# Turning batch 0's router scores on TensorE from a tile in the rounded float format, filled by a DMA

**Trace summary.** One profiled execution on the slowest core, in us unless ns is written; L12 is line 12 of the kernel. 1 busy time (PEld: TensorE's weight loads), 2 busy tenths in 40 slices (PEclk: granted clock), 3 DMA queues, 4 the chain that ended last, 5 costly groups with the idle time before them and its releaser, 6 DMA issues.

```text
span 296.5 us, 6302 instructions
## 1 busy us (share of the span) xinstructions
PE 286.2 (97%) x1942; PEld 260.9 (88%) x1942; DVE 223.2 (75%) x697; ACT 211.9 (71%) x582; POOL 144.1 (49%) x202
## 2 busy tenths in 40 slices
PE   6999999999999999999999999999999999999991
PEld 3887999999999999999999999999999999999991
DVE  2688777777777777777888788988778877498684
ACT  3588777777777777777777777777788777763632
POOL 3647533333333348655555755556556512184011
PEclk9999999999999999999999999999999999999998
DMA  6492111111111111111011111111110000000003
GB/s 188 115 308 67 45 32 36 34 33 35 35 35 35 35 36 33 40 35 39 32 28 36 32 37 35 36 38 35 39 36 20 19 21 0 2 1 0 2 21 121
DMA packets 17738, 13.42 MB, mean 45 GB/s; under 512 B 1433, under 2 KB 17458, under 8 KB 17714
## 3 DMA queue, kind: packets, MB, share of 16 engines
q1 hardware_dynamic: 17714, 13.13, 14.9%
HBM read 12.07 MB, written 1.05 MB: 44 GB/s over the span
## 4 chain that ended last, share of the span: by engine, by line
PE 88%; DVE 6%; ACT 2%; issue 1%; SPq 1%; DMA 1%; POOLq 0%; DVEq 0%; ACTq 0%
PE bank L363 17%; PE bank L365 17%; PE bank L364 16%; PE bank L462 11%; PE ps_out L363 6%; PE ps_out L365 6%; PE ps_out L364 6%; PE bank L512 2%; PE bank L442 2%; DMA bias_rows<-in_L_ffn_b 1%; DVE x L1047 1%; ACT squared L833 1%; PE bank L551 1%; DVE sel L1055 1%; PE bank L553 1%
## 5 line engine op out<-in xcount | busy, mean ns | idle before, releaser
L720 ACT ACTIVATE probs<-probs,negmax 128x512 f32<-128x512 f32 (+3 forms) x128 | 72.6, 575 | 7.0 <-DVE negmax L886 5.6
L1201 POOL TENSOR_TENSOR wd_hi<-wd_raw,zero 128x256 fp32r<-128x256 f32 x32 | 24.7, 772 | 94.0 <-DVE probs L943 88.4
L727 ACT CAST pT_hi<-bank 128x512 fp32r<-128x512 f32 (+2 forms) x96 | 43.5, 488 | 33.0 <-PE bank L462 33.0
L893 DVE TENSOR_TENSOR pT_lo<-bank,pT_hi 128x512 fp32r<-128x512 f32 (+2 forms) x96 | 53.0, 553 | 10.7 <-ACT pT_hi L727 10.6
L886 DVE CUSTOM_DVE_ANT_0 probs<-bank,mask_row 128x512 f32<-128x512 f32 (+3 forms) x128 | 59.2, 482 | 0.6 <-PE bank L365 0.6
L462 PE MATMUL bank<-ident,probs 128*128 128x128 f32 x320 | 45.3, 272 | 0.0
L462 PEld LDWEIGHTS bank<-ident,probs 128*128 128x128 f32 x320 | 38.5, 140 | 5.3 <-issue 0.2
L363 PE MATMUL ps_out<-wp_hi,yT_hi 128*128 128x256 f32 x128 | 38.6, 301 | 0.1
L363 PE MATMUL bank<-kT_hi,qT_hi 128*128 128x512 f32 (+2 forms) x96 | 37.7, 393 | 0.2 <-DVE qT_lo L840 0.2
L903 DVE TENSOR_TENSOR yT_lo<-bank,yT_hi 128x512 fp32r<-128x512 f32 x32 | 22.1, 691 | 19.0 <-PE bank L365 12.7
L365 PE MATMUL ps_out<-wp_hi,yT_lo 128*128 128x256 f32 x128 | 36.2, 283 | 0.0
(11 more groups left out here) (149 smaller groups left out, 741.8 us busy)
## 6 DMA issues: line engine op xcount, KB each, us to landing
wd_raw<-in_L_attn_W_d SPq DMA_DIRECT2D x32, 128.0 KB, 2.2
wp_raw<-in_L_attn_W_proj SPq DMA_DIRECT2D x32, 128.0 KB, 2.1
wf_raw<-in_L_ffn_w SPq DMA_DIRECT2D x2, 1024.0 KB, 7.2
x_nat<-in_L_attn_x SPq DMA_DIRECT2D x4, 256.0 KB, 3.3
out<-x SPq DMA_DIRECT2D x3, 256.0 KB, 2.2
out<-x SPq DMA_DIRECT2D x2, 128.0 KB, 1.9
wlat_raw<-in_L_attn_W_lat SPq DMA_DIRECT2D x1, 128.0 KB, 3.7
bproj_all<-in_L_attn_b_proj SPq DMA_DIRECT2D x1, 128.0 KB, 3.5
```

The costliest lines, as they stand in the source:

```text
L720: act.activation(p_tile(s, j), p_tile(s, j), ACT.Exp, bias=negmax[:, s, j:j + 1], scale=-1.0, accum_out=sums[:, s, j:j + 1]).then_inc(exp_ ...
L727: act.copy(pT_hi[:, turns[n][3]], turns[n][2]).then_inc(pt_hi_done, 1)
L893: dve.tensor_tensor(pT_lo[:, dst], src, pT_hi[:, dst].bitcast(F32), ALU.subtract).then_inc(pt_lo_done, 1)
L1201: pool.tensor_tensor(hi, src, nothing, ALU.add).then_inc(hi_done, 1)
```

**Old kernel.**

| what | value |
|---|---|
| time, median of 3 runs | 297.97 us (297.77 to 298.22) |
| the profiled execution's own time | 298.18 us |
| its span in the trace | 296.5 us |
| PE (TensorE matmul) busy | 286.2 us, 97% |
| DVE (VectorE) busy | 223.2 us, 75% |
| ACT (ScalarE) busy | 211.9 us, 71% |
| mean granted TensorE clock | 0.997 of full speed |
| share of PE in the chain of work that ended last | 88% |

**Task.**

```python
x = _layernorm(x + _L0_attn_ref(x, ...))          # x: (2, 512, 256)
x = _layernorm(x + _L0_ffn_ref(x, ...))

def _L0_ffn_ref(hidden_states, router_weight, router_bias, w1, b1, w2, b2):
    K = int(0.5 * s)
    scores = jnp.einsum('bsd,d->bs', hidden_states, router_weight) + router_bias[0]
    top_scores, indices = jax.lax.top_k(scores, K)
    weights = jax.nn.sigmoid(top_scores)
    selected = jnp.take_along_axis(hidden_states, indices[:, :, None], axis=1)
    h = jax.nn.gelu(jnp.einsum('bkd,df->bkf', selected, w1) + b1)
    processed = jnp.einsum('bkf,fd->bkd', h, w2) + b2
    weighted = processed * weights[:, :, None]
    ...                                            # scattered back by addition
```

**Patch.** A new tile `score_words` (128 x 4, `F32R`) is filled from batch 0's columns of `score` by a DMA on SyncE's queue, with the tile seen as plain `F32` so that the words are copied unchanged. TensorE waits for this DMA instead of for VectorE, and for the constants, and turns the columns of `score_words` against `ident_r` (the identity in `F32R`) into the bank seen as `F32R`. Batch 1's turn stays as it was. In the period's list of SyncE the DMA stands behind the period's two weight loads.

```diff
+        score_words = sb("score_words", [P, TILES], F32R)
...
+        score_moved = sem("score_moved")
...
                 if at.live(0) and at.fixed >= 1:
                     load_wp(at.p, at.place(0), at.head(0))
+                if at.fixed == AT_TURN:
+                    sp.wait_ge(score_done[0], 1)
+                    sp.dma_start(score_words[:, :].bitcast(F32), score[:, 0, :]).then_inc(score_moved, 16)
...
             def turn_scores(b, dst):
-                pe.wait_ge(score_done[b], 1)
+                if b:
+                    pe.wait_ge(score_done[b], 1)
+                else:
+                    pe.wait_ge(score_moved, 16)
+                    pe.wait_ge(consts, CONSTS)
                 for j in range(TILES):
-                    last = pe.transpose(dst[:, j * P:(j + 1) * P], score[:, b, j:j + 1].to_broadcast([P, P]), ident[:, :])
+                    if b:
+                        last = pe.transpose(dst[:, j * P:(j + 1) * P], score[:, b, j:j + 1].to_broadcast([P, P]),
+                                            ident[:, :])
+                    else:
+                        last = pe.transpose(dst[:, j * P:(j + 1) * P].bitcast(F32R),
+                                            score_words[:, j:j + 1].to_broadcast([P, P]), ident_r[:, :])
                 last.then_inc(score_turned[b], 1)
```

**Forecast.** The prediction took TensorE's gapless chain to bound the kernel; -0.09 us of turns plus 0 to 0.1 us of DMA wait summed to no measurable change, 297.95 us, 8 times in 10 between 297.5 and 298.5 us.

**After the run.** Change in run time: -0.14%.

The kernel with the change took 297.61 us (median of 20 runs, 297.52 to 297.99), the kernel before 298.06 us in the same comparison (median of 20 runs, 297.61 to 298.23). The ratio is 0.9986 with a 95% interval of 0.998 to 0.9992: faster by 0.45 us, and by the interval between 0.24 and 0.60 us. The profiled execution took 297.58 us, its span in the trace is 295.8 us, where it was 296.5 us before.

A forecast was written before the change was run, and what follows sets the result against it.

The forecast's parts named there:

- No change beyond 0.2%: Whole kernel: no measurable change, likeliest time 297.95 us; 89% chance of staying within 0.2%.
- the forecast class: Whole kernel's time within 0.2%, given 89%; faster by over 0.2% had 3%, slower by over 0.2% had 8%.
- TensorE bounds the stretch: Values' last matmuls through score turns to next head's score products: TensorE's time or waits enter the end almost one for one.
- The turn gives 0.09 us: Four score turns on TensorE: 0.44 to 0.28 us, the matmul behind them 0.23 to 0.30 us, net gain 0.09 us.
- The copy lands 1.9 to 2.2 us after the scores: 2 KB DMA before the first turn: lands at 189.65 to 189.95 us, about as TensorE arrives, costing 0 to 0.1 us.
- The way to slower: SBUF-to-SBUF copy in 128 pieces takes 2.9 us, TensorE stands 0.8 us, end at 298.64 us; slower by over 0.2% 8%.
- No work is put off behind the DMA: SyncE's queue: the period's two loads are ahead of the copy, and its own issue is short; no size given.
- The sum of -0.09 and 0 to 0.1 us: Whole kernel: -0.09 us of turns plus 0 to 0.1 us of DMA wait, no measurable change out of 298 us.

**Why the prediction was right, and which step of it was missing.**

The measured outcome is 0.45 us faster, with an interval of 0.24 to 0.60 us. Its cause, as far as the traces locate it, is two small gains in TensorE's stream, and the larger one is not in the work that the change does: the declaration of the new tile moves the tiles behind it to other addresses. To measure both, take the stretch of the attention from its first to its last plain score product (each of the 32 periods has one product of scores that is not split into a high and a low part). It is shorter by 0.20 us with the new tile and semaphore declared and not used (232.76 to 232.56 us), and by another 0.13 us with the change's turn (232.43 us). The medians agree in the direction but are coarser: the bare declarations took the kernel from 298.04 to 297.74 us, and with the whole change made but its tile declared where it moves no other, the kernel took 297.78 us against 298.07 us, with an interval (0.9984 to 1.0002) that also holds no change.

- **No change beyond 0.2%, 297.95 us, with a range of 297.5 to 298.5 us.** It came out at 297.61 us, 0.14% faster. That lies within the range and within the forecast class, but it is a gain clear of no change by its interval, where I expected next to nothing. That it still fell into the class is in part luck: the gain that I hadn't counted happened to be small against the class's 0.6 us.
- **TensorE bounds the stretch, so the turn counts one for one.** It held. The chain runs through TensorE without a gap at the turn, before and after, and TensorE waited for nobody there.
- **The turn gives 0.09 us: four turns from 0.44 to 0.28 us, and 0.07 us given back by the matmul behind them.** The turns took 0.27 us, and the matmul behind them 0.30 us. The gain is 0.10 us from the last matmuls of the values to the end of the first score product (0.89 to 0.79 us), and 0.11 to 0.13 us in the one period that holds the turn, where kernels with the same placement are compared (7.97 to 7.86 us with no tile moved, 7.95 or 7.96 to 7.83 us with the tiles moved by 32 bytes). The model for it, a turn of the same shape elsewhere in the same trace together with the matmul behind it, was the right one.
- **The copy lands 1.9 to 2.2 us after the scores and costs 0 to 0.1 us.** It was issued 0.03 us after the scores were written and landed 1.7 us later, 0.4 us before TensorE needed it. (187.74 us with 1.9 to 2.2 us added is 189.64 to 189.94 us, a hundredth less than I wrote.) The way to slower, a copy of 2.9 us that leaves TensorE waiting, stood on no row, and it didn't come. With VectorE writing the tile in place of the DMA, the stretch was the same 232.43 us: the wait costs nothing. The Trainium skill (DMA: Bandwidth & Descriptors, "Anatomy of one DMA — SWDGE (gpsimd) path") gives a fixed cost of about 2.0 us for a DMA of the software queue, whatever its size, most of it completion. This copy of 2 KB went by the hardware queue and took 1.7 us, against 2.1 us in the median for loads of 128 KB: a 64th of the bytes took 0.4 us less. The two also differ in their source (SBUF, and HBM), so no run here gives the effect of the size alone.
- **No work is put off behind the DMA, since SyncE's two loads are ahead of it.** This step was wrong. SyncE runs ahead of TensorE. The two loads ahead of the copy in the list were issued more than 9 us before it (at 176.54 and 178.06 us, the copy at 187.37 us), and the next two stood behind its wait and were issued 3.5 and 2.6 us later than before. GpSimd's next split of weights was released by VectorE after the same 2.76 us of idle time as before, so the error cost nothing. With the copy made but the old turn kept, the stretch was that of the bare declarations within 0.01 us (232.57 and 232.56 us).
- **The sum of -0.09 and 0 to 0.1 us.** This is the step that failed: it has no term for where the tiles start. By the program's allocation the declaration moved nearly every large tile behind it by 32 bytes, and this shortened a period of the stream from 7.520 to 7.513 us (135.36 and 135.24 us for 18 periods), 0.20 us over the stretch. With an unused tile of 64 bytes declared in its place it was 7.507 us, and the kernel took 297.36 us. With the declarations made but no tile moved it was 7.520 us again. The granted clock was 1.00 from 20 to 250 us in all of them.

What stays open: which operand's address matters, and by what mechanism. A start at a multiple of 64 bytes is not the answer. By the Trainium skill (SBUF — State Buffer, Operand start alignment) an operand must start at a multiple of its element size. By the program's allocation all starts here do, before and after (they moved by 32 and 64 bytes, multiples of 4), so this rule sets none of the kernels apart. Of the 0.45 us, 0.33 us are seen in the traces' stretch. The other 0.12 us are not located. They don't lie behind the stretch, which took 52.06 us before and 52.05 us after; the start of the program differed by up to 0.66 us from one trace to another; and the interval of the measurement, which begins at 0.24 us, holds 0.33 us.

**What to carry to other kernels.**

A change that declares a tile also moves every tile declared behind it, and in a kernel bound by one engine's gapless stream this alone can be worth more than the change's work: 0.2 us here with the 16-byte tile, by the stretch, and 0.7 us of 298 us with an unused tile of 64 bytes, by the medians. Only these two moves were tried, and both made the kernel faster; no run tells what another would do. So run a control that declares the tile and doesn't use it, or declare the tile behind all others, before an effect of a tenth of a per cent is credited to the work. A lead that is there before the changed work has run isn't the gain of that work. To read such effects in two traces, measure between the same two instructions in both, and leave out the start, whose loads differ from one execution to the next.

**What the runs showed of the hardware that I had not expected.**

- The same matmuls, in the same order, with nothing to wait for and at a granted clock of 1.00, followed each other every 119 ns in one placement of the tiles and every 114 ns in another (256 columns, rounded format, 11 steps in 1.31 and 1.25 us).
- A period of the stream that holds nothing but the attention's own work was the same to 0.02 us from head to head within a trace, and its mean depended on the placement: 7.520, 7.513 and 7.507 us in the mean for tiles moved by 0, 32 and 64 bytes.
- A DMA of 2 KB from SBUF to SBUF, 16 bytes in each of 128 partitions, landed 1.7 us after its issue, in each of the four traces that have it.
